# A re-timed weave of the in-order streams, three PSUM banks for attention scores and one for the mix, in a fused four-layer vision kernel

### What does this kernel compute?

```python
# layer 0: deformable sampling (gather of 4 groups x 9 points x 4 corners), then a projection, a norm and an MLP
y = dcn_core(xp, offset, mask) @ w_out + b_out
x = x + gamma1 * layer_norm(y, ln1_g, ln1_b)
m = gelu(x @ w_fc1 + b_fc1) @ w_fc2 + b_fc2
x = x + gamma2 * layer_norm(m, ln2_g, ln2_b)
# layer 1: x + conv3x3(group_norm(x)) @ W
# layer 2: t + q * kv, then 64 experts over pooled tokens (weights of 33.5 MB, read for each image)
# layer 3
def _L3_attn_ref(x):
    scores = jnp.einsum('bsd,btd->bst', x, x)
    attn_weights = jax.nn.softmax(scores, axis=-1)
    return jnp.einsum('bst,btd->bsd', attn_weights, x)
t = t + _L3_attn_ref(_ln_t(t))
t = t + _L3_ffn_ref(_ln_t(t))          # router, 8 experts, the best 2
```

### What was edited?

The mix of a query tile takes 128 columns: 127 channels of the values and the column of ones in place of the last channel. Four query tiles then fill exactly one bank of 512 columns, and ScalarE copies them out in one instruction where it took two. VectorE forms the sum of the 127 mixed channels and subtracts it, divided by the denominator, from the last channel. Scores use three banks (0, 1 and 4), so TensorE issues scores three steps ahead of the mix, where it was two. The plan is new as well: attention's chunk is planned at about 81 us and ends 66 us ahead of the next image's load, where it was 71 us; the expert weights at 1.28 us each, where it was 1.45; the load 4 us later; layer 0's projection, norms and MLP up to 6 us later behind their gather; and the offsets and corner weights of a coming tile 7 us earlier.

```diff
-        self.load = gathered_at(last_tile(n)) + 33
+        self.load = gathered_at(last_tile(n)) + 37
...
-        self.product = 1.45
+        self.product = 1.28
...
-        self.chunk = 71.0
+        later = gathered_at(last_tile(n + 1)) + 37 if n + 1 < N else self.attend + 570
+        self.chunk = (later - 66 - self.attend) / CHUNKS
...
-        val = rows[:, 0:KT * V1].rearrange("p (a c) -> p a c", a=KT)
+        val = rows[:, 0:KT * C].rearrange("p (a c) -> p a c", a=KT)
...
-        mixed = sb("mixed", [TT, CH, V1])
+        mixed = sb("mixed", [TT, CH, C])
+        msum = sb("msum", [TT, CH])
+        score_bank = [0, 1, 4]
...
@@ SyncE
-                        yield gathered_at(t) + 31
+                        yield gathered_at(t) + 35.5
                         sp.wait_ge(x2_ready, t + 1)
@@ TensorE, backs (now = gathered_at(t))
-                        yield now + 14.2
+                        yield now + 14.5
                         pe.wait_ge(sampT_ready, t + 1)
...
-                        yield now + 19
+                        yield now + 22
                         pe.wait_ge(x1_ready, t + 1)
...
-                        yield now + 19.4
+                        yield now + 22.4
                         pe.wait_ge(x1T_ready, t + 1)
...
-                        yield now + 23.5
+                        yield now + 26.5
                         pe.wait_ge(hT_ready, t + 1)
@@ TensorE, score
-                    out = bank[g % 2][0:k, 0:CT]
-                    if g >= 2:
-                        E_ready.wait(pe, n, g - 1)
+                    out = bank[score_bank[g % 3]][0:k, 0:CT]
+                    if g >= 3:
+                        E_ready.wait(pe, n, g - 2)
@@ TensorE, mix
-                        mm = nc.tensor.matmul(bank[3 + a // 2][0:TT, (a % 2) * V1:(a % 2 + 1) * V1],
+                        mm = nc.tensor.matmul(bank[3][0:TT, a * C:(a + 1) * C],
                                               E[0:k, g % 4, a * TT:(a + 1) * TT], val[0:k, t, :],
-                                              start=(t == 0 and a % 2 == 0), stop=(t == KT - 1), skip_group_check=True)
+                                              start=(t == 0 and a == 0), stop=(t == KT - 1), skip_group_check=True)
...
-                        for g in range(2):
+                        for g in range(3):
                             score(n, g)
                         for g in range(STEPS):
                             yield at.attend + at.step * g + 1.0
                             mix(n, g)
-                            if g + 2 < STEPS:
-                                score(n, g + 2)
+                            if g + 3 < STEPS:
+                                score(n, g + 3)
@@ ScalarE
-                        yield front_at(t, 35)
+                        yield front_at(t, 28)
                         act.wait_ge(logits_ready, t + 1)
...
-                        yield now + 16
+                        yield now + 19
                         root(2 * t + 1)
...
-                        yield now + 26.5
+                        yield now + 32
                         root(2 * t + 2)
...
-                                for k in range(2):
-                                    ins = S.copy(mixed[:, 2 * k:2 * k + 2].rearrange("p a c -> p (a c)"),
-                                                 bank[3 + k][0:TT, 0:2 * V1])
-                                ins.then_inc(mix_copied.sem, 1)
+                                S.copy(mixed[:].rearrange("p a c -> p (a c)"), bank[3][0:TT, 0:CH * C])\
+                                    .then_inc(mix_copied.sem, 1)
@@ VectorE, fronts
-                            yield gathered_at(t - 3) + 30
+                            yield gathered_at(t - 3) + 23
                             corner_weights(t - 1)
                         if t < TILES:
-                            yield front_at(t, 33)
+                            yield front_at(t, 25.5)
                             positions(t)
@@ VectorE, backs
-                        yield now + 15
+                        yield now + 18
                         dve.wait_ge(y_ready, t + 1)
...
-                        yield now + 17
+                        yield now + 20
                         norm(g1, b1, xin[:, s], x1[:], 2 * t + 1, x1_ready)
-                        yield now + 25
+                        yield now + 31
                         dve.wait_ge(m_ready, t + 1)
...
-                        yield now + 27.5
+                        yield now + 33
                         norm(g2, b2, x1[:], x2[:, s], 2 * t + 2, x2_ready)
@@ VectorE, routes
-                            cc.link(V.reciprocal(rden[:], mixed[:, :, C]))
+                            cc.link(V.reciprocal(rden[:], mixed[:, :, CL]))
+                            cc.link(V.tensor_reduce(msum[:], mixed[:, :, 0:CL], AX.X, ALU.add))
                             for a in range(CH):
-                                x = xt[:, j * CH + a, :]
-                                ins = V.scalar_tensor_tensor(x, mixed[:, a, 0:C], rden[:, a:a + 1], x, ALU.mult, ALU.add)
-                            ins.then_inc(mix_added.sem, 1)
+                                x = xt[:, j * CH + a, 0:CL]
+                                V.scalar_tensor_tensor(x, mixed[:, a, 0:CL], rden[:, a:a + 1], x, ALU.mult, ALU.add)
+                            cc.link(V.tensor_tensor(msum[:], msum[:], rden[:], ALU.mult))
+                            last = xt[:, j * CH:(j + 1) * CH, CL]
+                            V.tensor_tensor(last, last, msum[:], ALU.subtract).then_inc(mix_added.sem, 1)
```

More of the change, by code:

```diff
@@ L46 @@
 QUADS, PERQ = 4, EXPERTS // 4
-V1 = C + 1
+CL = C - 1
 class Turns:
@@ L553, in rest @@
                             for a, row, tile, key, count in key_parts(j):
-                                sp.dma_start(val[key:key + count, tile, 0:C], un[row:row + count, j % 2, a, :])\
+                                sp.dma_start(val[key:key + count, tile, 0:CL], un[row:row + count, j % 2, a, 0:CL])\
                                     .then_inc(val_landed[j % 2].sem, 16)
@@ L993, in backs @@
                         now = gathered_at(t)
-                        yield now + 13.6
+                        yield now + 13.8
                         act.wait_ge(samp_turned, t + 1)
                         S.copy(sampT[:], back_bank[:, 0:P]).then_inc(sampT_ready, 1)
-                        yield now + 16
+                        yield now + 19
                         root(2 * t + 1)
-                        yield now + 19.3
+                        yield now + 22.3
                         act.wait_ge(x1_turned, t + 1)
@@ L1002, in backs @@
                         S.preload_act_table_set("gelu_and_others")
-                        yield now + 19.5
+                        yield now + 22.5
                         act.wait_ge(h_ready, t + 1)
@@ L1137, in rest @@
                             k = key_rows(g % KT)
-                            S.activation(E[0:k, g % 4], bank[g % 2][0:k, 0:CT], ACT.Exp).then_inc(E_ready.sem, 1)
+                            S.activation(E[0:k, g % 4], bank[score_bank[g % 3]][0:k, 0:CT], ACT.Exp).then_inc(E_ready.sem, 1)
                             if g % KT == KT - 1:
@@ L1229, in fronts @@
                 def fronts():
-                    yield front_at(0, 32)
+                    yield front_at(0, 25)
                     dve.wait_ge(consts_landed, 16 * len(names))
@@ L1447, in rest @@
                         V.tensor_scalar(oe[:], ob[:], psum_e[:, 0:1], None, ALU.mult).then_inc(oe_ready.sem, 1)
-                        V.memset(val[:, :, C:V1], 1.0).then_inc(ones_set.sem, 1)
+                        V.memset(val[:, :, CL:C], 1.0).then_inc(ones_set.sem, 1)
                         for j in range(CHUNKS + 1):
```

### Where does the old version spend its time?

The page is one execution under the profiler, slowest core; times in us unless marked ns, Lnnn a source line. Parts: engine busy times, 40 slices in busy tenths (PEclk is TensorE's granted clock), DMA queues, the critical chain, the costliest instruction groups (busy, mean ns, idle before and its releaser), DMA issues.

```text
span 9976.4 us, 104005 instructions
## 1 busy us (share of the span) xinstructions
PE 6169.6 (62%) x33916; PEld 4232.7 (42%) x33916; DVE 6227.8 (62%) x14589; ACT 2688.8 (27%) x6234; POOL 6677.6 (67%) x7062
## 2 busy tenths in 40 slices
PE   4554255775567654775557745675557755576678
PEld 3443232553345432553335523454325533355356
DVE  6877565666666665666756666566656666566424
ACT  3333222322222222322222212222223212222222
POOL 5777777776777677766777677776777767776000
PEclk6666576887778776887768866787768867688889
DMA  4444325222422125212342125221252224321120
GB/s 150 129 138 133 99 64 183 60 56 68 161 86 57 55 71 185 63 55 69 104 142 60 52 70 167 80 58 54 71 189 60 57 68 129 118 59 52 60 92 6
DMA packets 582854, 905.71 MB, mean 91 GB/s; under 512 B 153488, under 2 KB 306960, under 8 KB 580252
## 3 DMA queue, kind: packets, MB, share of 16 engines
q0 software_dynamic: 225792, 462.87, 16.5%
q1 hardware_dynamic: 356520, 436.19, 13.3%
HBM read 788.36 MB, written 97.26 MB: 89 GB/s over the span
## 4 chain that ended last, share of the span: by engine, by line
POOL 31%; DVE 28%; PE 22%; issue 12%; ACT 6%; DMA 1%; SPq 0%; DVEq 0%; ACTq 0%; POOLq 0%
POOL got L583 31%; DVE samp L1314 10%; DVE got L1312 6%; PE bank L735 6%; PE bank L724 3%; PE bank L663 3%; PE bank L925 2%; DVE xt L1528 2%; PE back_bank L653 1%; DVE st L1337 1%; ACT L1009 1%; PE bank L593 1%; ACT L1002 1%; ACT hT L1006 1%; ACT wide L1138 1%
## 5 line engine op out<-in xcount | busy, mean ns | idle before, releaser
L583 POOL DMA_INDIRECT got<-patch_table,idx x7056 | 6675.1, 946 | 2541.7 <-issue 2128.6
L735 PE MATMUL bank<-rows,wide 128*112 128x129 f32 (+1 forms) x11200 | 1648.0, 294 | 489.4 <-ACT wide L1138 488.3
L735 PEld LDWEIGHTS bank<-rows,wide 128*112 128x112 f32 (+1 forms) x11200 | 1510.6, 192 | 846.2 <-ACT wide L1138 612.9
L1314 DVE TENSOR_REDUCE samp<-got 128x128 f32<-128x4608 f32 x196 | 1553.0, 7924 | 6.7
L1312 DVE TENSOR_TENSOR got<-got,front_bank 128x4608 f32<-128x4608 f32 x196 | 969.5, 4946 | 328.5 <-DMA got<-patch_table,idx 327.2
L1138 ACT ACTIVATE wide<-bank 128x448 f32<-128x448 f32 (+1 forms) x1400 | 736.4, 540 | 1320.4 <-PE bank L724 1315.2
L724 PE MATMUL bank<-uq,flat 128*128 128x448 f16 (+1 forms) x2800 | 1053.2, 377 | 16.6 <-ACT uq L1026 15.7
L1528 DVE SCALAR_TENSOR_TENSOR xt<-bank,share,xt 112x128 f32<-112x128 f32 x1792 | 626.4, 350 | 296.4 <-PE bank L925 244.6
L1329 DVE TENSOR_TENSOR y<-back_bank,c_b_fc 128x128 f32<-128x128 f32 x196 | 56.8, 290 | 1175.8 <-PE back_bank L653 1175.8
L925 PE MATMUL bank<-c_r_w,u4T 128*112 128x512 f32 x896 | 534.9, 696 | 346.4 <-DVE xt L1528 206.5
L724 PE MATMUL bank<-flat 128*128 128x448 f16 (+1 forms) x1400 | 527.3, 377 | 0.0
(11 more groups left out here) (233 smaller groups left out, 9466.8 us busy)
## 6 DMA issues: line engine op xcount, KB each, us to landing
ring<-in_e_w SPq DMA_DIRECT2D x1024, 256.0 KB
got<-patch_table,idx POOLq DMA_INDIRECT x7056
patch_table<-ring SPq DMA_DIRECT2D x224, 256.0 KB
rows<-in_xT SPq DMA_DIRECT2D x8, 1822.0 KB, 9.7
features<-sel SPq DMA_DIRECT2D x8, 1568.0 KB, 5.8
featT<-features SPq DMA_DIRECT2D x196, 64.0 KB
xin<-in_x SPq DMA_DIRECT2D x196, 64.0 KB
x_dram<-x SPq DMA_DIRECT2D x196, 64.0 KB
```

The costliest lines, as they stand in the source:

```text
L583: pool.indirect_dma_start(got[:, t % 2, k], None, table, bass.IndirectOffsetOnAxis(ap=idx[:, t % 3, k:k + 1], axis=0))\
L735: mm = nc.tensor.matmul(bank[3 + a // 2][0:TT, (a % 2) * V1:(a % 2 + 1) * V1], E[0:k, g % 4, a * TT:(a + 1) * TT], val[0:k, t, :], start=( ...
L1314: V.tensor_reduce(samp[:].rearrange("p (g c) -> p g c", g=GROUPS), got[:, s].rearrange("p (g k) (q c) -> p g c (k q)", g=GROUPS, q=4), AX. ...
```

### How long did it take before?

| what | before |
|---|---|
| median of 3 runs | 9993.64 us (9992.71 to 10000.46) |
| the profiled execution | 9978.17 us, span 9976.4 us |
| granted TensorE clock over the span | 0.758 |
| busy: TensorE 6169.6, VectorE 6227.8, GpSimd 6677.6, ScalarE 2688.8 us | 62%, 62%, 67%, 27% |
| chain of waits: GpSimd 31%, VectorE 28%, TensorE 22%, issue 12%, ScalarE 6% | of the span |

### Faster or slower?

The kernel took 9696.82 us (median of 4 runs, 9682.06 to 9698.14) against 9993.17 us for the kernel before on the same chip. The ratio is 0.97, with a 95% interval of 0.9683 to 0.9717. The profiled execution has a span of 9680.2 us, at a granted clock of 0.77 where it was 0.758.

A forecast was written before the change was run, and what follows sets the result against it. GpSimd's gathers were taken to set the pace until the last one, after which the last image's layers run alone; 9993.6 - 240 (gather waits) - 5 (tail) gave 9750 us, rounded up, range 9670 to 9910.

The forecast's parts named there:

- The limit and the size of the pot: GpSimd's gathers set the pace; of its 343.4 us wait for VectorE's sampling sum about 70%, 240 us, would go.
- layer 0's steps where their inputs are ready: In the new plan, layer 0 steps placed where inputs are ready; part of the 240 us, no size of its own.
- third score bank: In attention, it lets TensorE run one step further ahead; part of the 240 us, no size of its own.
- Attention's pace: Attention's chunk at 71 us was tighter than engines keep; about 81 us helps, within the 240 us, not sized separately.
- The part that runs alone: In the tail after the last gather, one column in 129 and a few exponential waits save perhaps 5 us.
- The fear of a late hand-over: A late last attention chunk holds the next image's load: 40 us at each of 7 hand-overs, about 10270 us; slower 0.08.

The follow-up runs named there:

- the PSUM part alone: The changed kernel with every planned time of before, keeping three score banks, one mix bank, 128 columns and the sum on VectorE: 10024.8 us, ratio 1.0042.
- the whole plan: The kernel before with all planned times of the change, two score banks and the two-bank mix of 129 columns kept: 9671.4 us, ratio 0.9685.

### Why the direction was right, and where the reasons were wrong

**The limit and the size of the pot: right.** The forecast was that GpSimd's gathers set the pace until their end, that their wait of 343.4 us for VectorE's sampling sum was all that could be won there, and that about 70% of it would go, for 9750 us. The wait fell to 34.5 us, which is 90% of it. The last gather came 293.2 us earlier, and the kernel took 9696.8 us against 9993.2. The share was the term that was set too low. It had been put on three reasons together (a slower attention, layer 0's steps where their inputs are ready, a third score bank), with no price for each, so that 9750 us came near is no proof of the reasons: by the runs two of the three are worth little or nothing, and in that the nearness is luck.

**The main cause.** VectorE runs its stream in order, and the plan before put layer 0's steps into the streams ahead of the time at which their inputs are ready: VectorE stood 1175.8 us before the MLP's result and 359.9 us before the projection's, while the sampling sum that frees GpSimd's buffer was further back in the same stream. The kernel before with nothing changed but those steps behind the gather (and the store and load that hang on them), moved 0.2 to 6 us later in the plan, took 9752.2 us, 237 us less than before, and GpSimd's wait for the sampling sum fell from 343.4 to 110.6 us. The other way round, the changed kernel with all of layer 0's planned times put back took 9965.6 us, a ratio of 0.9977 to before, and that wait was 318.3 us. That these steps' places in the streams cause the gain is shown by both runs. That it is VectorE's stand before the MLP's result that holds the sampling sums is what the timelines show, for part of the waits. In the stretches from one sampling sum to the next, wherever GpSimd waited for that next one, VectorE stood 460 us before the MLP's result in the kernel before (66 stretches) and 17 us in the changed one (19 stretches), added up from the timelines.

**Attention's pace as the first reason: wrong.** The prediction put the loss on a chunk of attention packed into 71 us, tighter than the engines keep, and named the slower pace of 81 us first. The place was right for the most part: 226.5 of GpSimd's 343.4 us of waiting fell within attention and 90.7 in the 120 us behind it. The cause was not: with the chunk put back to 71 us in the changed kernel it took 9716.6 us, 20 us more (31 us by the ratios, 0.9731 and 0.97), and GpSimd's wait was 82.3 us. The step that failed was to take the stage in which the time was lost for the reason that it was lost. The page before showed the other reason, in its row of VectorE's 1175.8 us of idle time before the sum with the MLP's result, and the prediction named layer 0's steps only in passing.

**The third score bank as a gain: wrong.** It was to let TensorE run one step further ahead. With the PSUM part alone, under the plan of before, the kernel took 10024.8 us, 0.42% (0.25% to 0.59%) slower than before, with GpSimd's wait up from 343.4 to 381.1 us. With the new plan alone, two score banks and the mix in two, it took 9671.4 us, 25 us below the whole change, though the intervals of the two ratios overlap (0.9669 to 0.9701 and 0.9683 to 0.9717). With only the third score bank taken back it took 9688.1 us at the ratio of the whole change. So the third bank brought nothing that can be measured, and the part as a whole costs something under the old plan and at best little under the new one. Two sums bear on it. One column fewer in the mix did not shorten it: under the plan of before, at the same granted clock of 0.758, a mix matmul took 294 ns in the mean with 129 columns and 294 with 128 (296 in the changed kernel, at 0.77). And the chain between two chunks grew on VectorE. These are the changed kernel's groups (busy us, mean ns):

```profile
L1476 DVE TENSOR_REDUCE msum<-mixed 112x4 f32<-112x508 f32 x56 | 38.2, 682 | 1.9
...
L1482 DVE TENSOR_TENSOR xt<-xt,msum 112x4 f32<-112x4 f32 x56 | 10.1, 180 | 1.9
...
L1480 DVE TENSOR_TENSOR msum<-msum,rden 112x4 f32<-112x4 f32 x56 | 8.7, 155 | 0.0
```

682 + 180 + 155 ns is about 1.0 us per chunk more, against 0.17 us saved by one copy of 585 ns in place of two of 376. Over the last image's 7 chunks, less that copy, that would be 6 us, an estimate. The time from the last sampling sum to the end was 4.1 us longer with the PSUM part than without it under the new plan, and 5.5 under the old one, but it also differed by up to 5.0 us (710.6 to 715.6) among the five kernels without the PSUM part. Neither the size of this cost nor that the chain is what costs it is shown.

**The part that runs alone: no gain.** 5 us were expected from one column fewer and fewer waits for the exponential, and the added VectorE work was counted only while gathers go on. From the last gather to the end it was 757.5 us before and is 754.5 after, but from the last sampling sum to the end it was 711.9 and is 714.7. The term is small either way.

**The fear of a late hand-over: it did not come.** In the plan the last chunk of attention ends 66 us ahead of the next image's load, and the store of its result only 4 us ahead of it. Had that cost 40 us at each of 7 hand-overs, it would show as waits of GpSimd, which are 34.5 us in all.

**What stays open.** The parts do not add up singly. Moving only the second norm's steps gave 67 us and only the earlier offsets and corner weights 63, but all steps behind the gather 237; the whole plan gave 317. In the run with the second norm's steps alone, VectorE's stand before the MLP's result fell by 788 us and GpSimd's wait by only 66, and the stand before the projection's result grew. Its timeline shows VectorE standing 14.32 us before the first instruction of attention's chunk where it stood 11.23 us before the MLP's result in the kernel before, and GpSimd's wait behind it was 17.20 us where it was 13.13. In the stretches ahead of the late sampling sums, its stand before the MLP's result came to 59 us (460 before), that before the first instruction of attention's chunk to 92 us (18 before), and those before the two sums with the results of layer 3's experts to 256 us (193 before). So the stand moved from one instruction to others. Whether it is the first norm's 3 us that free the rest, or TensorE's and ScalarE's steps of the same set, was not separated, and the faster expert weights and the later load were not tried by themselves.

### What carries over to other kernels?

In a kernel whose engines run hand-woven in-order streams, read for each engine the instruction in front of which it stands idle longest, even where that engine is not the bottleneck: here the bottleneck's 343 us of waiting hung on an order in which VectorE stood 1176 us before one add. Then read the stands that lie ahead of the step the bottleneck waits for, and look at them again after each change: with one stand cut by 788 us alone, others took its place and the bottleneck waited 66 us less. A step belongs in the plan where its input is ready, and 0.2 to 6 us later for one group of steps was worth 237 us of 9989. Change a consistent set of steps on all engines together and time each set by itself, since moving half of one moved the stand to the next wait, and a PSUM part that came along with the gain cost time under the old plan.

### What did the runs show of the hardware?

The gather's pace is the issue of its instructions, not the engine's busy time: one took 944 ns in the median and had about 0.30 us in front of it, so that GpSimd at full pace counts as busy only 45.37 us of 60. A page that shows it 69% busy over the span is near its limit wherever the gathers run.

A long idle time does no harm by itself. VectorE's stand before the MLP's result was 477.1 us in the kernel of 9752.2 us, with all the steps behind the gather later, and 387.4 us in the one of 9914.0 us, with only the second norm's steps later. What counts is whether the sampling sum behind a stand comes later than GpSimd needs it: 10.26 us of standing at 4184.9 us in the kernel before cost GpSimd nothing, and 11.23 us at 4387.7 us ended in a wait of 13.13.
